# Wider matmuls for a second norm and a spiking layer, with their halves added on VectorE

**Trace summary.** How to read it: one execution, slowest core, us unless ns; L and a number is a source line. 1 busy time by engine, 2 the same in 40 slices (tenths; PEclk the granted TensorE clock), 3 DMA queues, 4 the chain that set the end, 5 groups by cost and what they waited for, 6 DMA issues and landing times.

```text
span 565.0 us, 12268 instructions; the slowest of 8 cores (560.4 to 565.0 us)
## 1 busy us (share of the span) xinstructions
PE 547.9 (97%) x3818; PEld 541.7 (96%) x3818; DVE 503.8 (89%) x1667; ACT 365.0 (65%) x928; POOL 333.7 (59%) x528
## 2 busy tenths in 40 slices
PE   6988999999999999999999999999999999999995
PEld 6988999999999999999999999999999999999895
DVE  3767699999999999999999999999999999978775
ACT  2478675767777575777767576766757677674641
POOL 4265665676655567675555667655556775555620
PEclk8999899999999999999999999999999999999997
DMA  8943234433133343413334342323434322121000
GB/s 193 275 114 112 60 111 114 126 111 102 43 101 124 113 127 113 122 53 74 120 113 127 113 127 73 73 95 111 127 113 128 95 79 71 53 71 64 9 7 22
DMA packets 15853, 56.19 MB, mean 99 GB/s; under 512 B 2759, under 2 KB 8268, under 8 KB 12812
## 3 DMA queue, kind: packets, MB, share of 16 engines
q1 hardware_dynamic: 15788, 55.40, 34.1%
HBM read 52.25 MB, written 3.15 MB: 98 GB/s over the span
## 4 chain that ended last, share of the span: by engine, by line
PE 91%; issue 4%; ACT 1%; POOL 1%; DVE 1%; POOLq 1%; DVEq 0%
PE f_ps L387 16%; PE f_ps L388 15%; PE f_ps L347 14%; PE f_ps L349 14%; PE lif_ps L432 9%; PE lif_ps L450 8%; PE t_ps L373 5%; PE t_ps L374 5%; PE misc_ps L398 2%; PE f_ps L432 2%; PE misc_ps L407 1%; PE misc_ps L408 1%; POOL mixed L976 1%; POOLq L936 1%; POOL xT L944 0%
## 5 line engine op out<-in xcount | busy, mean ns | idle before, releaser
L976 POOL TENSOR_TENSOR mixed<-gelu,mixed 128x192 f32<-128x192 f32 x256 | 136.7, 567 | 19.5 <-DVE mixed L807 19.5
L347 PE MATMUL f_ps<-fc_w,xT 96*128 96x196 f32 x512 | 128.9, 333 | 3.4 <-ACT gelu L521 3.4
L387 PE MATMUL f_ps<-fc_main,hT_main 128*128 128x192 f32 x512 | 128.3, 332 | 0.3 <-ACT hT_tail L546 0.3
L349 PE MATMUL f_ps<-fc_w,xT 97*128 97x196 f32 x512 | 127.7, 330 | 0.0
L388 PE MATMUL f_ps<-fc_tail,hT_tail 68*128 68x192 f32 x512 | 125.2, 325 | 0.0
L960 POOL TENSOR_TENSOR rstd<-var,minus_half 128x2 f32<-128x2 f32 x32 | 22.4, 700 | 136.2 <-DVE var L738 136.2
L347 PEld LDWEIGHTS f_ps<-fc_w,xT 96*128 96x128 f32 x512 | 90.0, 191 | 4.4 <-ACT gelu L521 4.4
L349 PEld LDWEIGHTS f_ps<-fc_w,xT 97*128 97x128 f32 x512 | 91.9, 191 | 0.0
L388 PEld LDWEIGHTS f_ps<-fc_tail,hT_tail 68*128 68x128 f32 x512 | 90.4, 190 | 0.0
L663 DVE BATCH_NORM_STATS2 bn<-xT 96x6 f32<-96x512 f32 x128 | 79.9, 675 | 7.1 <-DMA xT<-x_cols 7.1
L820 DVE TENSOR_TENSOR x<-f_ps,xs 128x384 f32<-128x384 f32 x128 | 70.4, 550 | 17.5 <-PE f_ps L388 16.6
(11 more groups left out here) (103 smaller groups left out, 1125.7 us busy)
## 6 DMA issues: line engine op xcount, KB each, us to landing
xs<-x_rows SPq DMA_DIRECT2D x32, 768.0 KB, 5.3
xT<-x_cols SPq DMA_DIRECT2D x31, 768.0 KB, 7.6
out<-result SPq DMA_DIRECT2D x32, 96.0 KB, 5.1
xT<-x_cols SPq DMA_DIRECT2D x2, 384.0 KB, 6.1
w_raw<-w_t SPq DMA_DIRECT2D x1, 576.0 KB, 17.1
u<-w_t SPq DMA_DIRECT2D x1, 384.0 KB, 15.4
u<-w_t SPq DMA_DIRECT2D x2, 192.0 KB, 16.2
fc_w<-fc_cat SPq DMA_DIRECT2D x2, 73.5 KB
```

The source lines that it names most:

```text
L347: nc.tensor.matmul(f1_out[p % 2][:, a, :], cols[0:CUT, 0, tile], fc1_w[0:CUT, 0, :], start=True, stop=False)
L349: last = nc.tensor.matmul(f1_out[p % 2][:, a, :], cols[:, 1, tile], fc1_w[:, 1, :], start=False, stop=True)
L387: nc.tensor.matmul(f2_out[p % 2][:, a, :], hT_main[:, tile], fc2_main[:], start=True, stop=False)
L976: last = nc.gpsimd.tensor_tensor(mixed[i % 2][:, j, 0:C].rearrange("p (e u) -> p e u", e=E), gelu[i % 2][:, j, :].rearrange("p (e u) -> p ...
```

**Starting point.**

| what | value |
|---|---|
| time, median of 3 runs | 566.98 us (565.38 to 567.26) |
| profiled execution: its time, span | 566.78 us, 565.0 us |
| PE busy | 547.9 us (97%) |
| DVE busy | 503.8 us (89%) |
| ACT, POOL busy | 365.0 us (65%), 333.7 us (59%) |
| the chain that ended last | PE 91%, issue 4%, all others 1% or less |
| PE and DVE busy, of the 50 us from 300 to 350 | 50.00 us, 47.75 us |
| granted TensorE clock in that stretch | 1.00 |

**Computes.**

```python
# x: (32, 32, 32, 192) f32; the 32 images are the time steps of the spiking layer
x = x + moe(group_norm(x))      # 4 experts of 48 hidden units, the top 2 weighed by a softmax router
x = x + spiking(group_norm(x))  # group_norm: 32 groups of 6 channels, mean and variance over an image

def spiking(x):                 # T = 32 steps, 1024 tokens, 192 -> 768 -> 192
    h  = einsum('tbnd,hd->tbnh', x, W1) + b1;  s1 = lif(h)
    y  = einsum('tbnh,dh->tbnd', s1, W2) + b2; return lif(y)

def lif_step(v, xt):
    v = v + (xt - v) / 2; s = (v >= 1); return v * (1 - s), s
```

**Patch.** The second norm's matmul takes all four rows of sums at once, 128 columns, and the two halves are added later, in the masked product and its reduction on VectorE. It stands one slot earlier (3, not 4), and VectorE's steps on it are woven in between the router's steps of slot 3; the weights of the experts are written in slot 4, not 5. The second spiking layer's matmul takes the high and low parts side by side, 384 columns, and VectorE adds both regions of PSUM to the carried potential in two steps. GpSimd adds the four pairs of tiles one after the other as a running sum. One of the warm-up calls issues 8 matmuls, not 12.

```diff
--- before.py
+++ after.py
@@ -84,7 +84,7 @@
 
 def gn2_slots(i, images):
 
-    return (4, 4, 7) if i < images else (5, 5, 7) if i == images else (0, 2, 3)
+    return (3, 3, 7) if i < images else (5, 5, 7) if i == images else (0, 2, 3)
 
 
 def spiking_moe_kernel(nc, x_cols, x_rows, fc1_cat, fc1_b, router_b, fc2_rows, fc2_b, w1_t, b1, w2_t, b2,
@@ -169,9 +169,9 @@
         hT_tail = sb("hT_tail", [TAIL + E, S])
         x1 = sb("x1", [P, TILES, C])
         squares = sb("squares", [P, TILES, C])
-        halves = sb("halves", [P, TILES // 2, C])
+        halves = sb("halves", [P, 2, C])
         sums2 = sb("sums2", [P, 2, 2, GROUPS])
-        picked2 = sb("picked2", [P, 2, 2, GROUPS])
+        picked2 = sb("picked2", [P, 2, 2, 2, GROUPS])
         stat2 = sb("stat2", [P, 2, 2])
         square2 = sb("square2", [P, 2])
         shift2 = sb("shift2", [P, 2])
@@ -394,10 +394,8 @@
                 pe.wait_ge(sums_ready, t + 1)
 
                 pe.wait_ge(x1T_ready, t + 1)
-                for h in range(2):
-                    last = nc.tensor.matmul(misc_ps[:, 0:2 * GROUPS], ones[:],
-                                            sums2[:, h, :, :].rearrange("p k g -> p (k g)"), start=h == 0, stop=h == 1)
-                last.then_inc(gn2_done, 1)
+                nc.tensor.matmul(misc_ps[:, 0:4 * GROUPS], ones[:], sums2[:].rearrange("p h k g -> p (h k g)"),
+                                 start=True, stop=True).then_inc(gn2_done, 1)
 
             def own_transposes(t):
                 pe.wait_ge(x1_ready, PAIRS * t + 1)
@@ -446,9 +444,9 @@
                     if m % HALF_M == 0:
 
                         pe.wait_ge(chain_done, chains_before[q] + 2 * n + m // HALF_M + 1)
-                    for part in range(2):
-                        last = nc.tensor.matmul(lif_ps[:, 0:C], spikes[:, m, n, :], w2_parts[:, m, part, :],
-                                                start=m == 0 and part == 0, stop=m == M - 1 and part == 1)
+                    last = nc.tensor.matmul(lif_ps[:, 0:2 * C], spikes[:, m, n, :],
+                                            w2_parts[:, m, :, :].rearrange("p a c -> p (a c)"), start=m == 0,
+                                            stop=m == M - 1)
                 last.then_inc(lif2_done, 1)
 
 
@@ -483,7 +481,7 @@
                     if slot == gn2_slots(i, T)[0] and 0 <= i - 2 < T:
                         group_norm2(i - 2)
                     if (i, slot) == (-2, 6):
-                        warm_up(WARM_UP)
+                        warm_up(WARM_UP - 4)
 
                         pe.wait_ge(rows_set, 1)
                     for q, n in plan["lif2"].get((i, slot), []):
@@ -708,21 +706,23 @@
 
             def sums_of_values(t):
                 dve.wait_ge(halves_ready, t + 1)
-                nc.vector.tensor_reduce(sums2[:, 0, 0, :], halves[:, 0:2, :].rearrange("p j (g c) -> p g j c", g=GROUPS),
+                nc.vector.tensor_reduce(sums2[:, 0, 0, :], halves[:].rearrange("p j (g c) -> p g j c", g=GROUPS),
                                         AX.XY, ALU.add).then_inc(sums_ready, 1)
 
             def pick_groups2(t):
                 dve.wait_ge(gn2_done, t + 1)
-                sums = misc_ps[:, 0:2 * GROUPS].rearrange("p (k g) -> p k g", k=2).unsqueeze(1)
-                nc.vector.tensor_tensor(picked2[:], sums.to_broadcast([P, 2, 2, GROUPS]),
-                                        gmask[:].unsqueeze(2).to_broadcast([P, 2, 2, GROUPS]), ALU.mult)\
+                sums = misc_ps[:, 0:4 * GROUPS].rearrange("p (k g) -> p k g", k=4).unsqueeze(1)
+                nc.vector.tensor_tensor(picked2[:].rearrange("p m h k g -> p m (h k) g"),
+                                        sums.to_broadcast([P, 2, 4, GROUPS]),
+                                        gmask[:].unsqueeze(2).to_broadcast([P, 2, 4, GROUPS]), ALU.mult)\
                     .then_inc(gn2_read, 1)
 
             def means2(t):
                 dve.wait_ge(gn2_read, t + 1)
 
                 dve.wait_ge(rstd2_ready, t)
-                land("stat2", nc.vector.tensor_reduce(stat2[:], picked2[:], AX.X, ALU.add))
+                land("stat2", nc.vector.tensor_reduce(stat2[:], picked2[:].rearrange("p m h k g -> p m k h g"),
+                                                       AX.XY, ALU.add))
 
             def mean_square2():
                 need("stat2")
@@ -841,8 +841,12 @@
                 t = groups[q][0] + n
                 dve.wait_ge(carry2_ready, t + 1)
                 dve.wait_ge(lif2_done, t + 1)
-                nc.vector.scalar_tensor_tensor(u2[:], carry2[:], 0.5, lif_ps[:, 0:C], ALU.mult, ALU.add)\
-                    .then_inc(y_read, 1)
+                land("low sum", nc.vector.scalar_tensor_tensor(u2[:], carry2[:], 0.5, lif_ps[:, C:2 * C], ALU.mult,
+                                                               ALU.add))
+
+            def second_sums(q, n):
+                need("low sum")
+                nc.vector.tensor_tensor(u2[:], lif_ps[:, 0:C], u2[:], ALU.add).then_inc(y_read, 1)
 
             def second_spikes(q, n):
                 t = groups[q][0] + n
@@ -875,18 +879,31 @@
                         second_potentials(*piece)
                     if slot in (1, 2) and norm:
                         channel_stats(i + 2, slot - 1)
+                    scales = summed and slot == scales_slot
                     if slot == 3:
                         if norm:
                             channel_means(i + 2, 0)
                             channel_means(i + 2, 1)
+                        if scales:
+                            pick_groups2(s)
                         if route:
                             compare_logits(i)
+                        if scales:
+                            means2(s)
+                        if route:
                             shift_logits()
+                        if scales:
+                            mean_square2()
+                        if route:
                             ranks()
+                        if scales:
+                            minus_variance2()
                         if norm:
                             channel_mean_squares(i + 2)
-
-                    scales = summed and slot == scales_slot
+                        if scales:
+                            bounded_variance2()
+
+                    scales = scales and slot != 3
                     weigh = route and slot == 4
                     if weigh:
                         exp_denominators(i)
@@ -912,7 +929,6 @@
                     if weigh:
                         denominators()
                         reciprocals()
-                    if slot == 5 and route:
                         expert_weights(i)
                     if norm:
                         if slot == 6:
@@ -928,6 +944,7 @@
                     for piece in chains:
                         chain_spikes(*piece)
                     for piece in seconds:
+                        second_sums(*piece)
                         second_spikes(*piece)
 
         @block.gpsimd
@@ -982,13 +999,13 @@
             def sums_of_tiles(t):
 
                 pool.wait_ge(sums_ready, t)
-                for h in range(2):
-                    pool.wait_ge(x1_ready, PAIRS * t + 2 * h + 2)
-                    nc.gpsimd.tensor_tensor(halves[:, 2 * h:2 * h + 2, :], x1[:, PAIRS * h:PAIRS * h + 2, :],
-                                            x1[:, PAIRS * h + 2:PAIRS * h + 4, :], ALU.add)
-                fence()
-                nc.gpsimd.tensor_tensor(halves[:, 0:2, :], halves[:, 0:2, :], halves[:, 2:4, :], ALU.add)\
-                    .then_inc(halves_ready, 1)
+                for p in range(1, PAIRS):
+                    pool.wait_ge(x1_ready, PAIRS * t + p + 1)
+                    so_far = x1[:, 0:2, :] if p == 1 else halves[:]
+                    last = nc.gpsimd.tensor_tensor(halves[:], so_far, x1[:, 2 * p:2 * p + 2, :], ALU.add)
+                    if p < PAIRS - 1:
+                        fence()
+                last.then_inc(halves_ready, 1)
 
             def second_carry(t):
 
```

**Outcome.** New time over old: 1.058, so slower.

The changed kernel took 600.04 us (median), against 566.69 us for the kernel before beside it: a ratio of 1.058 (1.055 to 1.061), 33.4 us slower. One of the changed kernel's executions was slow (623.1 us, the cores of one die at a lower clock), and the ratio leaves it out.

The account below looks back on a forecast made before the run. The prediction took the bound to pass from TensorE (32.58 us a pair) to VectorE (32.8 to 33.8): 0.1 to 0.6 us an image over some 27 images, +3 to +17 us, less up to 1 at the start; 577 us, range 560 to 588.

Parts of the forecast that it names:

- TensorE sets the time before, VectorE after: Steady loop: TensorE bounds before, 32.58 us for two images; after, VectorE does, at 0.1 to 0.6 us an image more.
- TensorE saves 0.55 us an image: Second-layer matmuls from 1.40 to about 1.0 us, norm's passes from 0.37 to about 0.22; TensorE alone 31.5 us a pair.
- VectorE pays 1.15 us an image, 2.3 for two: Second addition, longer spike wait and doubled product and sum, 0.65 us an image, plus 0.5 of bare dependences.
- The second additions (and the wait of the spike step behind each): Second spiking layer: another addition from PSUM, 0.34 us or 0.26 by spacing; the spike step waits about 0.12 more.
- Doubling the norm's mask product and sum: Second norm on VectorE: masked product (0.29 us) and its sum double their elements, about 0.13 us each.
- The bare waits: Router's steps alone in slot 4: some four or five bare dependences an image, about 0.12 us each, 0.5 together.
- About 1.1 us of VectorE's waiting in two images would absorb part of that: VectorE's demand before: 32.58 less roughly 1.1 us waiting a pair, 31.5; after, 33.8, or 32.8 without bare latencies.
- Some 27 images: Steady loop: 0.1 to 0.6 us an image more, over some 27 images, gives +3 to +17 us.
- GpSimd's running sums: A follow-up's theory, not the prediction's: running sums end later, on the path; old sums and order give 576 to 580 us.
- The earlier expert weights: A follow-up's theory: GpSimd's earlier products collide with VectorE's chain steps in slot 4; weights back in slot 5 give 584 to 590 us.

**Why the time rose three times as much as was forecast.**

The prediction said slower, 577 us with 560 to 588 as its range; 600.04 us lies above it: 33.4 us more, where some 10 were forecast. The steady loop repeats every two images. One has the chain steps of the first spiking layer behind its slot 3, the other both outputs of the second spiking layer and, at its end, the low parts of the normalised values. The steps of the prediction:

- **TensorE sets the time before, VectorE after: right.** TensorE was busy all of the 50 us from 300 to 350, and the chain of waits was 91% TensorE; after the change TensorE is busy 46.3 us of 50 at the same granted clock of 1.00, and 56% of the chain is VectorE.
- **TensorE saves 0.55 us an image: 0.4 in fact, and of no use.** The norm's passes went from 0.37 to 0.22 us as reckoned. The six 384-column matmuls took 1.15 us where the twelve of 192 columns took 1.40; 1.0 had been reckoned, from one column a cycle. The first takes 0.29 us up to the next and the others 0.172 each; the 118 ns that the forecast read at 256 columns would scale to 0.177. The Trainium skill (TensorE: Matmul & The Clock Gate, "Wait — 56ns, not 53.3ns?") gives N / 2.4 GHz + 2.5 ns from start to start of warm matmuls; an estimate by that rule is 162 ns at 384 columns, and for these fp32r matmuls the trace has 172.
- **VectorE pays 1.15 us an image, 2.3 for two: right in sum, partly by luck.** Two images take 34.83 us against 32.61, 2.22 more. The second additions (and the wait of the spike step behind each) were put at 0.76 us for two images; the wide matmuls and these additions alone lengthened two images by 0.46. Doubling the norm's mask product and sum was put at 0.52. It cost 0.24 and 0.27 us in slots 3 and 4 of the two images, and another 0.33 behind them, for which the sum had no term. The bare waits, where a small step has nothing between it and the one it needs, were put at 1.0; the new places of the norm and of the expert weights together cost 0.94.
- **About 1.1 us of VectorE's waiting in two images would absorb part of that: this is the step that failed.** The forecast took the old waits off, 32.58 to 31.5, put nothing in their place, and so came to 33.8 for two images where 34.83 were measured. The old waits (0.9 us for two images by the trace) did go in the changed kernel, but GpSimd, for which the sum had no term, took up their room. Each image runs on VectorE up to the expert weights, then through GpSimd's products and sums, and VectorE's next image begins with those sums. In the changed kernel, where the weights are written earlier and GpSimd works beside VectorE's chain steps, those steps and the low parts took 18.6 us longer over the run. With the weights alone put back to their late place they took 17.6 us less than that (in three of four groups of steps), VectorE waited 18.4 us for GpSimd's sums instead, and the kernel took 600.03 us. In the old order, with the norm's doubled work, VectorE's wait for TensorE fell from 5.4 to 1.8 us in 330, and its wait for GpSimd's sums rose from 2.1 to 13.6. Only one addition was largely absorbed: of the two in a pair, the one behind the residual cost 0.06 us, the one in slots 1 and 2 0.38.
- **Some 27 images: fair for the steady loop.** Over 26 images the changed kernel fell behind by 28.4 us; some 5 us more lie in the start and the tail.

So the main cause is that VectorE's steps grew ahead of the expert weights, in the stretch of each image that GpSimd's work and the next image hang on: of the 2.22 us that two images gained, 2.17 are in VectorE's slots 3 and 4. The runs divide the 33.4 us into steps. The wide matmuls with the second addition took the kernel from the 566.34 us measured beside it to 573.16, 6.8 more. The norm's single matmul with its doubled mask product and sum (and the fewer warm-ups) took it to 586.07, 12.9 more: 0.51 us in slots 3 and 4 of two images, and 0.33 behind them, because GpSimd took 8.82 us from its first product to the end of its sums where it had taken 8.49. The norm in slot 3 took it to 600.03, 14.0 more, all of it in slots 3 and 4: 0.33 and 0.48 us. The expert weights in slot 4 added nothing, 600.04. The norm's place is the largest of them; with the new order alone, none of the wide matmuls and no added additions, the kernel took 584.73 us, 18.4 more than before.

Why the norm's place costs so much is shown in part. In the old order its five steps stood between the router's steps, which each wait for the one before, and slot 4 took 1.87 us; without the five it still takes 1.78, while slot 3 grew by 0.88, about a quarter of a microsecond of it for the doubling. With three of the norm's steps put back as fillers, in the kernel that had the new order alone, slots 3 and 4 of one image in two were 0.24 us shorter and the kernel took 582.47 us. In the other image the gain met a wait for ScalarE of 0.30 us. So the bare waits are shown as a part of the order's cost; the rest was not separated.

Two rivals fell. GpSimd's running sums: with the old sums put back besides the old order the kernel took 586.07 us, as with the running ones. The earlier expert weights: with the weights put back alone it took 600.03 us. The eight fewer warm-up passes were not tried by themselves. They stand in the start. The first image's sum of values, the step of VectorE that begins on GpSimd's sums, came 0.1 to 1.1 us later than before in the four kernels with fewer warm-ups, and 0.9 to 1.6 us earlier in the three others, so that at most some 3 us may be theirs.

**What to carry to other kernels.**

Idle time of an in-order engine could not simply be subtracted here: read where it stands, which instruction of another engine hangs on the stretch that grows, and which engine closes the stretch that has the idle time. Count every engine on that path, the one with the smallest busy share too; GpSimd was busy 59% of the span before, and still took up what the waits for TensorE gave back. With TensorE busy 50.00 of 50 us and VectorE 47.75, each of the variants that moved work from the first to the second was slower. Small steps of one chain that stood between those of another were nearly free, 0.09 us for five; before moving such steps, count them by the difference from start to start with and without them, not by their durations.

**What the runs showed of the hardware.**

A VectorE step with two inputs in SBUF took longer while GpSimd worked. Two steps of the same form in VectorE's timeline of the kernel before:

```profile
539.09 1.00 DVE L745 TENSOR_TENSOR x1n<-x1T,x1n 64x128 fp32r<-64x128 f32 x1
...
550.18 0.29 DVE L745 TENSOR_TENSOR x1n<-x1T,x1n 64x128 fp32r<-64x128 f32 x1
```

and GpSimd's timeline there:

```profile
538.92 1.03 POOL L987 TENSOR_TENSOR halves<-x 128x384 f32<-128x384 f32 x1 [3.17 <-DVE x L820]
540.09 1.00 POOL L990 TENSOR_TENSOR halves<-halves 128x384 f32<-128x384 f32 x1
...
548.28 0.19 POOL L962 TENSOR_TENSOR shift<-stat,rstd 128x2 f32<-128x2 f32 x1
551.33 0.64 POOL L999 TENSOR_TENSOR carry<-v,b_rows 128x192 f32<-128x192 f32 x1 [2.85 <-DVE v L850]
```

The first overlaps GpSimd's addition that began at 538.92 and ends as the next begins, at 540.09; the second, with GpSimd idle, takes 0.29 us. The Trainium skill (SBUF — State Buffer, "Who interferes with whom") says that such a step contends with a GpSimd instruction that reads SBUF, that the lock is exclusive, and that the order of issue decides which of the two is blocked; these rows agree.

I had not expected the spacing of the fp32r matmuls. At a granted clock of 1.00, from start to start within a group and without its first, it was 111 to 112 ns at 192 columns, 117 at 256, and 172 to 173 at 384.
